# A decoder layer in float32: the next pair's transposes and three gate groups ahead of the output projection, and the softmax division behind attention

## The chip, the cores and the metric

One core of a Trainium2 chip runs the whole program in one launch. The metric is the time of an execution on the device in microseconds (us), as the median of several runs. Five engines work at once, each with an instruction queue of its own that it goes through in order: TensorE (PE, matmuls; its weight loads are shown apart as PEld), VectorE (DVE), ScalarE (ACT), GpSimd (POOL) and SyncE (SP, which issues the loads and stores). They are tied together by semaphores alone: an instruction waits until a counter has reached a value.

## What is computed

Sixteen batches of 256 rows of 512 values go through three residual blocks. Cut to what matters here:

```python
# 1. gated scan: an attention-free mixer
xn = layernorm(x)
r = silu(xn @ Wr); f = sigmoid(xn @ Wf); c = silu(xn @ Wc)
h = scan along the rows of  h[t] = f[t] * h[t-1] + (1 - f[t]) * c[t]
x = x + (r * rmsnorm(h) * ln_scale) @ Wo
# 2. cross attention over the channels, of a batch (input2 is the context ctx)
theta = theta_w @ input2 + b;  phi = phi_w @ layernorm(x) + b;  g = g_w @ layernorm(x) + b
p = softmax(theta.T @ phi)                 # 512 x 512, rows divided by their sums
t_x = (p @ g.T).T                          # 128 x 512
h = relu((t_x - mean) / sqrt(var + eps) * ln_gamma + ln_beta)   # mean and var over all of t_x
x = x + out_w @ h + out_b + input2
# 3. feed-forward with weights of -1, 0, 1
x = x + (layernorm(x) * ffn_gamma + ffn_beta) @ ternary(weight).T + bias
```

Matmuls keep nearly float32's precision: every operand is split into a high part (a copy in the matmul's type, `_hi`) and the rest (`_lo`), and a product is three matmuls: high by high, low by high, high by low.

## The kernel before

The batches go in eight pairs. Block 1 of a pair works on both batches at once (512 columns), blocks 2 and 3 on one batch after another. They are staged one pair apart: while block 1 of pair i runs, blocks 2 and 3 of pair i-1 do. In the code `back(i, 0)` and `back(i, 1)` are the two batches of pair i-1, here called the **first half** and the **second half**, and the **output projection** of pair i (`mix_out` on PE, `finish` on the others) comes behind both. Each engine has its own `back`, `finish` and `step`; the first pair and the last are written out around the loop, and behind it `back(PAIRS, 0)` and `back(PAIRS, 1)` run the last two batches with no block 1 beside them.

Block 1 of a pair on PE: `transpose_x` (16 transposes of the normalized x into four PSUM banks: Z0, Z1, Z2 and W4), and `gates`, 48 **chunks** of three matmuls. Four chunks make a group, one of 128 columns of one gate, in the order F0 C0 F1 C1 F2 C2 F3 C3 R0 R1 R2 R3; a group takes one of the three Z banks in turn, and the fourth group waits until the first has been read (a tanh on ACT for F, a tanh and a product on DVE, L1241, for C and R). Before the gates ACT copies each transposed bank to `xt_hi` (L676) and DVE subtracts to `xt_lo` (L1235).

The order on PE is written out by hand. `back` runs the steps of blocks 2 and 3: `projections` (g, phi, theta), `turn_g`, `scores` (L1026), `turn_prob` (16 transposes of the probabilities, L1050), `attend` (L1057), `mean_over` (L1067) and `second_over` (L1071; sums over partitions for mean and variance), `attn_out` (L1077), `turn_z` (L1090), `feed` (L1101, L1106). Between them it calls `fill(n)`, n chunks of gates; the numbers stand in a table:

```python
FILLS = ((6, 4, 6, 0, 4, 2, 4, 2, 2, 2, 0), (1, 0, 5, 1, 2, 1, 2, 2, 0, 1, 1))
WARM = ((13, 6, 14, 0, 6, 0, 10, 6, 0, 0, 0), (0, 0, 8, 0, 0, 5, 3, 12, 0, 1, 0))
```

One row for each half (32 and 16 chunks). Places 0 to 8 and 10 lie: ahead of the projections, ahead of the scores, ahead of turn_prob, ahead of attend, ahead of mean_over, ahead of second_over, ahead of attn_out, behind attn_out, ahead of feed, behind feed; place 9 is ahead of theta. Where there are no gates, `WARM` puts as many matmuls whose results are not used. `mix_out` multiplies the gated rows with Wo (48 matmuls, L955, L956, L960, waiting for ACT's copies L710 and DVE's L1309), in three parts: banks of rows 0 and 1, the sums of squares for the rms (L974), then the bank of row 2, `transpose_x` of the next pair, and the bank of row 3.

DVE's queue in a half: in the first the statistics of the next x (`stats_x` L1212, `shift_x` L1229) and C's first product (L1241), then low parts of phi, theta and g (L1392, L1397, L1402), the four row maxima of the scores (L1408), between and behind them the division: reciprocals of the row sums (L1412) and four scales of the probabilities (L1416); low parts of the transposed probabilities (L1437), the statistics of t_x straight from PSUM (L1442 to L1467), the residual (L1479), the mean of its rows, and (x - mean) * gamma (L1492), whose result PE transposes in `turn_z`. Between these stand the scan's steps. In the second half the scan goes up level by level on DVE (L339 to L353), at the top on POOL (L512 to L531), and down again on DVE (L379, L381), and the R products stand among the statistics. `finish` forms the rows for the projection (`mix`: L1291 to L1309, with R3's product in it), adds block 3's residual, takes the rms (L1375), adds block 1's residual (L1339) and makes the next pair's `xt_lo`.

ACT's queue has tanh, the exponentials with their row sums (L769), the high copies (`pt_high` L775, `z_high` two copies L793), the squares for variances (L720, L787) and the normalizations (L669, L727). POOL has the square roots (L476), part of the scan, and the sums that need no PSUM. SP's `load_x` for the next pair waits for `transpose_x` of the current one, as there is one buffer; each step of SP is in order: load x, then context, residual and store of each batch.

## Time and profile before

| | us |
|---|---|
| median of 3 runs | 858.7 (858.1 to 859.16) |
| profiled execution | 857.79 |
| its span, first to last instruction | 855.8 |
| PE busy | 753.3 (88%) |
| DVE busy | 688.3 (80%) |
| ACT busy | 425.1 (50%) |
| POOL busy | 390.8 (46%) |
| mean granted clock of PE | 0.975 of full speed |

The profiled execution is 2.0 us longer than its span. The profile names an instruction by line, engine, operation and tiles, and puts behind an idle time what ended it (`<-`). Matmuls overlap: a row's duration of 0.40 us is longer than the step from one start to the next. The granted clock is that of TensorE as the chip grants it, a mean over a stretch; it has two levels, 2.4 GHz (1.00) and 1.2 GHz (0.50).

### The profile page before, as it was taken

What the parts mean: (1) busy time and instruction counts of PE and PEld (TensorE: products, weight loads), DVE (VectorE), ACT (ScalarE), POOL (GpSimd) and SP (SyncE); (2) the same over time, 40 slices, a digit from 0 to 9 for tenths busy, and PEclk for the clock granted to TensorE, in tenths of its full rate; (3) what the DMA queues carried; (4) which work ended last, traced back from release to release, by engine and by line L of the source; (5) the groups of instructions that cost most, each with busy time, mean ns of one, the idle gap of its engine ahead of it and who ended that gap; (6) DMA issues with size and microseconds to landing.
All of it is one profiled execution on the core that took longest, in us unless ns stands there. A gap on an engine that the chain in (4) does not pass through costs nothing.

```text
span 855.8 us, 11462 instructions
## 1 busy us (share of the span) xinstructions
PE 753.3 (88%) x3392; PEld 582.4 (68%) x3392; DVE 688.3 (80%) x1399; ACT 425.1 (50%) x843; POOL 390.8 (46%) x486
## 2 busy tenths in 40 slices
PE   2978999889986999879997999879998899979986
PEld 2865777568764876657774777658766687747774
DVE  4896779887899779897798878997798957987774
ACT  4562666256634556336652566345563375424451
POOL 0266236642646317562366426463175623565131
PEclk9998999999999999999999999999999899998999
DMA  7603201130111302012011301013020100111010
GB/s 228 190 2 74 50 22 53 36 83 5 37 37 49 74 0 74 25 49 49 25 49 48 74 0 42 32 49 74 0 74 25 49 1 26 49 50 26 0 50 25
DMA packets 15478, 40.65 MB, mean 47 GB/s; under 512 B 3680, under 2 KB 4192, under 8 KB 15456
## 3 DMA queue, kind: packets, MB, share of 16 engines
q1 hardware_dynamic: 13808, 40.38, 17.4%
q10 hardware_dynamic: 1648, 0.01, 0.1%
q8 instruction: 10, 0.16, 0.1%
q14 instruction: 12, 0.10, 0.0%
HBM read 31.99 MB, written 8.39 MB: 47 GB/s over the span
## 4 chain that ended last, share of the span: by engine, by line
PE 34%; DVE 29%; issue 14%; POOL 13%; DMA 5%; ACT 2%; DVEq 1%; SPq 1%; POOLq 0%; ACTq 0%
DMA x_in<-in_x_dram 5%; PE z L939 5%; PE z L940 5%; PE z L943 5%; DVE prob L1416 2%; PE work L955 2%; DVE r L1304 2%; PE work L960 2%; POOL fin L583 2%; PE work L1050 2%; PE work L956 2%; DVE cs L381 2%; DVE cs L1263 2%; DVE tt L379 2%; POOL tt L516 2%
## 5 line engine op out<-in xcount | busy, mean ns | idle before, releaser
L476 POOL TENSOR_TENSOR per_row<-per_row,minus_half 128x2 f32<-128x2 f32 (+1 forms) x48 | 38.7, 805 | 136.8 <-DVE per_row L1349 57.7
L955 PE MATMUL work<-wo_hi,pt_hi 128*128 128x512 f32 x128 | 60.7, 474 | 31.9 <-ACT pt_hi L710 31.9
L487 POOL TENSOR_TENSOR gs<-gs,cs 128x256 f32<-128x256 f32 x32 | 30.5, 958 | 90.0 <-DVE cs L1241 90.0
L548 POOL TENSOR_TENSOR fs<-fs 128x512 f32<-128x512 f32 x24 | 51.6, 2148 | 36.1 <-ACT fs L707 33.8
L769 ACT ACTIVATE prob<-work,per_row 128x512 f32<-128x512 f32 x64 | 43.2, 687 | 32.0 <-DVE per_row L1408 32.0
L955 PEld LDWEIGHTS work<-wo_hi,pt_hi 128*128 128x128 f32 x128 | 27.8, 217 | 45.9 <-ACT pt_hi L710 36.2
L956 PE MATMUL work<-wo_lo,pt_hi 128*128 128x512 f32 x128 | 56.7, 443 | 0.0
L939 PE MATMUL z<-xt_hi,wr_hi 128*128 128x512 f32 x128 | 53.2, 415 | 1.7 <-DVE r L1241 0.8
L1437 DVE TENSOR_TENSOR pt_lo<-work,pt_hi 128x512 fp32r<-128x512 f32 x64 | 41.5, 684 | 16.1 <-ACT pt_hi L775 16.1
L939 PE MATMUL z<-xt_hi,wf_hi 128*128 128x512 f32 x128 | 52.3, 409 | 0.0
L939 PE MATMUL z<-xt_hi,wc_hi 128*128 128x512 f32 x128 | 51.6, 403 | 0.0
L779 ACT ACTIVATE th_hi<-gt 128x512 fp32r<-128x512 f32 x16 | 10.1, 631 | 83.2 <-DVE gt L1467 83.2
L940 PE MATMUL z<-xt_hi,wf_lo 128*128 128x512 f32 x128 | 50.7, 396 | 0.0
L943 PE MATMUL z<-xt_lo,wf_hi 128*128 128x512 f32 x128 | 50.7, 396 | 0.0
L940 PE MATMUL z<-xt_hi,wc_lo 128*128 128x512 f32 x128 | 50.4, 394 | 0.0
L943 PE MATMUL z<-xt_lo,wc_hi 128*128 128x512 f32 x128 | 50.4, 394 | 0.0
L940 PE MATMUL z<-xt_hi,wr_lo 128*128 128x512 f32 x128 | 50.4, 394 | 0.0
L943 PE MATMUL z<-xt_lo,wr_hi 128*128 128x512 f32 x128 | 50.2, 392 | 0.0
L495 POOL TENSOR_TENSOR tt<-fs,cs 128x256 f32<-128x256 f32 x32 | 31.1, 973 | 34.9 <-DVE cs L1241 24.0
L707 ACT ACTIVATE fs<-cs 128x512 f32<-128x512 f32 x32 | 19.9, 622 | 54.1 <-DVE cs L1299 54.1
L960 PE MATMUL work<-wo_hi,pt_lo 128*128 128x512 f32 x128 | 45.3, 425 | 0.0
L583 POOL TENSOR_TENSOR fin<-res,bias_bc 128x512 f32<-128x512 f32 x32 | 45.0, 1429 | 0.0
(193 smaller groups left out, 2352.7 us busy)
## 6 DMA issues: line engine op xcount, KB each, us to landing
x_in<-in_x_dram SPq DMA_DIRECT2D x16, 512.0 KB, 6.7
res<-in_x_dram SPq DMA_DIRECT2D x32, 256.0 KB, 3.8
cx<-in_ctx_dram SPq DMA_DIRECT2D x32, 256.0 KB, 3.8
out_dram<-fin SPq DMA_DIRECT2D x32, 256.0 KB, 3.2
prob<-in_L_attn_Wf_dram SPq DMA_DIRECT2D x1, 1024.0 KB, 9.6
res<-in_L_attn_Wr_dram SPq DMA_DIRECT2D x1, 1024.0 KB, 13.4
prob<-in_L_ffn_weight_dram SPq DMA_DIRECT2D x1, 1024.0 KB, 5.6
res<-in_L_attn_Wo_dram SPq DMA_DIRECT2D x1, 1024.0 KB, 5.5
```

What stands on the lines that cost most here:

```text
L476: pool.tensor_tensor(out_ap, in_ap, minus_half[:, 0:width], ALU.pow).then_inc(done, 1)
L495: pool.tensor_tensor(product, fb, ca, ALU.mult).then_inc(up0_t, 1)
L548: pool.tensor_tensor(fs[:, 0, :], fs[:, 0, :], fs[:, e, :], ALU.add).then_inc(hsq_done, 1)
L583: pool.tensor_tensor(fin[:, s, :], res[:, b * ST + s, :], bias_bc[:, :], ALU.add)\
L769: act.activation(prob[:, k, :], SC[k][:, :], ACT.Exp, bias=nmax[:, k:k + 1], accum_out=rsum[:, k:k + 1]).then_inc(exp_done, 1)
L939: pe.matmul(bank[:, :], w_hi[m][:, k, cut], xt_hi[:, k, :], start=(k == 0), stop=False)
L940: pe.matmul(bank[:, :], w_lo[m][:, k, cut], xt_hi[:, k, :], start=False, stop=False)
L943: mm = pe.matmul(bank[:, :], w_hi[m][:, k, cut], xt_lo[:, k, :], start=False, stop=(k == KT - 1))
L955: pe.matmul(Y[q][:, :], rh_hi[:, k, cut], wo_hi[:, k, :], start=(k == 0), stop=False)
L956: pe.matmul(Y[q][:, :], rh_hi[:, k, cut], wo_lo[:, k, :], start=False, stop=False)
L960: mm = pe.matmul(Y[q][:, :], rh_lo[:, k - 1, q * P:(q + 1) * P], wo_hi[:, k - 1, :], start=False, stop=(k == KT))
L1437: dve.tensor_tensor(pt_lo[:, k, :], W[k][:, :], f32(pt_hi[:, k, :]), ALU.subtract)\
```

## The change

1. `transpose_x` of pair i+1 leaves `mix_out` and stands in the second half of pair i: two banks ahead of `second_over`, two ahead of `attn_out`. A Z bank is free when the R product that reads it is done, W4 when the new product on t_x is done. ACT's copies and DVE's subtractions go along.
2. The first 12 chunks of pair i+1 (F0, C0, F1) leave the first half and stand in the second half of the pair before: four behind `attn_out`, three ahead of `feed`, five behind it (`NEXT`). Their tanh and C0's product stand in `finish`. The first half keeps 20 chunks; the 16 of the second all stand ahead of `mean_over`, since the R products must be done before the transposes. Without a next pair 36 matmuls without use stand in place of the 12 chunks.
3. The probabilities stay undivided. Behind the exponentials DVE takes one reciprocal of all four row sums; PE, inside `attend`, transposes it, spread over 128 columns, into a bank (`turn_rinv`, four transposes); ACT copies that to `rinv_bc`; and behind attention DVE multiplies t_x by it, from PSUM into `gt`, ahead of the statistics.
4. (x - mean) for block 3 is made on ACT (`centre_c`, two activations ahead of the squares); gamma is applied per partition behind the transposes, in ACT's high copies (now four of 256 columns) and in DVE's low parts (four). Gamma's load is a small one on ACT's queue in place of a broadcast on SP's.
5. At the start the transposes, low parts and 12 chunks of pair 1, and the bias sum, come ahead of DVE's last scan levels and of the first output projection, in place of 10 matmuls without use.

```diff
+                act.wait_ge(rinv_t, n + 1)
+                need(act, t_x_done, n)
+                act.activation(rinv_bc[:, :], W[0][:, :], ACT.Copy).then_inc(rinv_bc_done, 1)
...
+            def centre_c(n, b):
+
+                for s in range(ST):
                     act.wait_ge(c_mean_done, n * ST + (s + 1))
-                    need(act, c_sq_done, n * ST + s)
-                    act.activation(gt[:, :], res[:, b * ST + s, :], ACT.Square, bias=c_mean[:, s:s + 1], scale=-1.0,
-                                   accum_out=c_ve[:, s:s + 1]).then_inc(c_sq_done, 1)
+                    act.activation(fz[:, s, :], res[:, b * ST + s, :], ACT.Identity, bias=c_mean[:, s:s + 1])\
+                       .then_inc(zg_done, 1)
...
-                    act.activation(cz_hi[:, c * D:(c + 1) * D], w[:, :], ACT.Copy).then_inc(z_hi_done, 1)
+                    for k in range(2 * c, 2 * c + 2):
+                        at = k * ST * P
+                        act.activation(cz_hi[:, at:at + ST * P], w[:, at - c * D:at - c * D + ST * P], ACT.Copy,
+                                       scale=gamma_c[:, k:k + 1]).then_inc(z_hi_done, 1)
...
                 rh_high(t)
+                if load_next:
+                    gate_c(t + 1, 0)
                 ctx_high(t * 2)
                 if load_next:
-                    xt_high(t + 1, range(0, 2))
+                    gate_f(t + 1, 0)
                 square_b(t * 2, 0)
                 if load_next:
-                    xt_high(t + 1, range(2, KT))
+                    gate_f(t + 1, 1)
                 norm_f(t * 2, 0)
                 fx_high(t * 2, 0)
                 square_b(t * 2 + 1, 1)
...
                 proj_high(n, b)
+                if first:
+                    gate_c(i, 1)
                 if b == 0:
                     norm_f(n + 1, 1)
                 g_high(n)
+                if first:
+                    gate_f(i, 2)
+                if second:
+                    gate_r(i, 0)
                 softmax(n)
                 if first:
-                    gate_f(i, 1)
+                    gate_c(i, 2)
                 if second:
-                    gate_r(i, 0)
+                    gate_r(i, 1)
                 pt_high(n)
-                if first:
-                    gate_c(i, 1)
+                if second:
+                    gate_r(i, 2)
+                    gate_r(i, 3)
                 if b == 0:
                     fx_high(n + 1, 1)
                 if first:
-                    gate_f(i, 2)
-                if second:
-                    gate_r(i, 1)
+                    gate_f(i, 3)
+                if second and load_next:
+                    xt_high(i + 1, range(0, 2))
                 relu_high(n)
-                if first:
-                    gate_c(i, 2)
-                    gate_f(i, 3)
-                if second:
-                    gate_r(i, 2)
+                if second and load_next:
+                    xt_high(i + 1, range(2, KT))
+                centre_c(n, b)
                 square_c(n, b)
                 z_high(n)
...
+            def transpose_x(t, tiles):
                 pe.wait_ge(xn_done, t * QT + QT)
-                need(pe, r_done, t * KT)
-                for k in range(KT):
-                    if k == KT - 1:
-                        need(pe, m_ve_done, t)
+                for k in tiles:
+                    if k < KT - 1:
+                        need(pe, r_done, t * KT + (k + 2 - KT) if not isinstance(t, int) or t > 0 else 0)
+                    else:
+                        need(pe, t_x_done, t * 2 - 2)
...
-                mix_part(t, range(ST, QT - 1))
-                if next_x:
-                    transpose_x(t + 1)
-                mix_part(t, range(QT - 1, QT))
+                mix_part(t, range(ST, QT))
...
+            def turn_rinv(n):
+
+                pe.wait_ge(rinv_done, n + 1)
+                for k in range(KT):
+                    mm = pe.transpose(W[0][:, k * P:(k + 1) * P], rinv[:, k:k + 1].to_broadcast([P, P]), ident[:, :])
+                mm.then_inc(rinv_t, 1)
...
+                    if j == 1:
+                        turn_rinv(n)
...
-            pe.wait_ge(r_done, KT)
-            keep_warm(10)
-            mix_out(0, True)
-
-
-            FILLS = ((6, 4, 6, 0, 4, 2, 4, 2, 2, 2, 0), (1, 0, 5, 1, 2, 1, 2, 2, 0, 1, 1))
-
+            pe.wait_ge(bias_done, 1)
+            transpose_x(1, range(KT))
+            gates(1, 0, EARLY)
+            mix_out(0)
+
+
+            FILLS = ((6, 2, 4, 0, 2, 1, 2, 1, 1, 1, 0), (2, 1, 6, 3, 2, 0, 0, 0, 0, 2, 0))
+            NEXT = (0, 0, 0, 0, 0, 0, 0, 4, 3, 0, 5)
...
                 mean_over(n)
                 fill(fills[5])
+                turn_next(range(0, 2))
                 second_over(n)
                 fill(fills[6])
+                turn_next(range(2, KT))
                 attn_out(n)
                 fill(fills[7])
+                fill_next(7)
                 if b == 0:
                     pe.wait_ge(fx_lo_done, (n + 1) * ST + ST)
                     project_high(4, 2, fh)
                     project_low(4, 2, fl, g_mm)
                 turn_z(n)
                 fill(fills[8])
+                fill_next(8)
                 feed(n)
                 fill(fills[10])
+                fill_next(10)
...
+                if load_next:
+                    gate_c(t + 1, 0)
...
+            def row_norm(n):
+                dve.wait_ge(exp_done, n * KT + KT)
+                dve.reciprocal(rinv[:, :], rsum[:, :]).then_inc(rinv_done, 1)
...
-                dve.bn_stats(t_raw[:, :], W[4][:, :]).then_inc(t_raw_done, 1)
+                dve.wait_ge(rinv_bc_done, n + 1)
+                dve.tensor_tensor(gt[:, :], W[4][:, :], rinv_bc[:, :], ALU.mult).then_inc(t_x_done, 1)
+                dve.wait_ge(t_x_done, n + 1)
+                dve.bn_stats(t_raw[:, :], gt[:, :]).then_inc(t_raw_done, 1)
...
+                for k in range(KT):
+                    at, w = k * ST * P, W[3] if k < 2 else W[0]
+                    dve.wait_ge(z_hi_done, n * KT + 2 * (k // 2 + 1))
+                    dve.scalar_tensor_tensor(out=cz_lo[:, at:at + ST * P], in0=w[:, at % D:at % D + ST * P],
+                                             scalar=gamma_c[:, k:k + 1], in1=f32(cz_hi[:, at:at + ST * P]),
+                                             op0=ALU.mult, op1=ALU.subtract).then_inc(z_lo_done, 1)
...
+            dve.wait_ge(bias_mm, 1)
+            dve.wait_ge(wide_here, 16 * 3)
+            dve.tensor_tensor(bias_bc[:, :], W[4][:, :], bias_bc[:, :], ALU.add).then_inc(bias_done, 1)
+            xt_low(1, range(KT))
...
                 g_low(n)
                 if first:
                     up0_left(i, 0)
+                    gate_c(i, 1)
                 softmax(n)
+                if first:
+                    up0_left(i, 1)
                 if second:
-
+                    gate_r(i, 0)
                     up_product_c(dve, i, 2)
                     up_left(i, 2)
+                    row_norm(n)
                     pt_low(n, [0])
                     up_product_f(dve, i, 2)
                     pt_low(n, [1])
...
                     up_left(i, 3)
                     up_product_f(dve, i, 3)
                     up_join(dve, i, 3)
+                    gate_r(i, 1)
                 else:
+                    row_norm(n)
                     pt_low(n)
                 if first:
-                    gate_c(i, 1)
-                    up0_left(i, 1)
+                    gate_c(i, 2)
                 t_mean(n)
+                if second:
+                    gate_r(i, 2)
                 t_second(n)
+                if second:
+                    gate_r(i, 3)
                 t_var(n)
-                if second:
-                    gate_r(i, 0)
                 if b == 0:
                     fx_low(n + 1, [0])
+                if second and load_next:
+                    xt_low(i + 1, [0])
                 t_norm(n)
                 if b == 0:
                     fx_low(n + 1, [1])
-                if second:
-                    gate_r(i, 1)
+                if second and load_next:
+                    xt_low(i + 1, [1])
                 relu_low(n)
-                if second:
-                    gate_r(i, 2)
                 if first:
-                    gate_c(i, 2)
+                    up0_left(i, 2)
+                if second and load_next:
+                    xt_low(i + 1, [2])
                 residual_2(n, b)
                 stats_c(n, b)
+                if second and load_next:
+                    xt_low(i + 1, [3])
```

## Rows read from the trace of the kernel before

**Rows 1.** the page: busy time by engine; the chain that ended last.
```profile
PE 753.3 (88%) x3392; PEld 582.4 (68%) x3392; DVE 688.3 (80%) x1399; ACT 425.1 (50%) x843; POOL 390.8 (46%) x486
...
PE 34%; DVE 29%; issue 14%; POOL 13%; DMA 5%; ACT 2%; DVEq 1%; SPq 1%; POOLq 0%; ACTq 0%
```

**Rows 2.** windows: us, busy of PE, PEld, DVE, ACT, POOL, clock, DMA.
```profile
288.74:332.00 43.26, 42.60 (x200) 34.15 (x199) 34.23 (x74) 28.35 (x55) 15.76 (x16) 1.00 0.13 31
332.00:367.90 35.90, 30.96 (x139) 22.42 (x137) 32.06 (x62) 13.22 (x28) 22.43 (x38) 1.00 0.14 44
367.90:388.24 20.34, 16.25 (x73) 12.39 (x73) 17.45 (x36) 9.71 (x19) 10.47 (x7) 0.92 0.24 62
```

**Rows 3.** line L1375: instructions, duration in ns, first and last start in us.
```profile
L1375 DVE TENSOR_SCALAR per_row<-work x8: 160/163/163, 82.5 to 779.1; 128x4 f32<-128x4 f32 x8
```

**Rows 4.** PE's timeline, first half: start us, us, what [wait before].
```profile
302.08 0.47 PE L1026 MATMUL work<-ph_hi,th_hi 128*128 128x512 f32 x1 [0.18 <-DVE ph_lo L1392]
...
309.10 1.91 PE L1050 MATMUL work<-ident,prob 128*128 128x128 f32 x16
...
316.37 0.28 PE L1067 MATMUL work<-t_s,avg 128*128 128x1 f32 x2
...
331.98 0.40 PE L939 MATMUL z<-xt_hi,wr_hi 128*128 128x512 f32 x1
332.22 0.40 PE L940 MATMUL z<-xt_hi,wr_lo 128*128 128x512 f32 x1
```

**Rows 5.** timeline of DVE in the same pair.
```profile
293.90 2.48 DVE L1212 BATCH_NORM_STATS2 a_raw<-x_in 128x6 f32<-128x512 f32 x4 [0.81 <-DMA x_in<-in_x_dram]
...
298.25 2.35 DVE L1229 SCALAR_TENSOR_TENSOR per_row<-a_mv,per_row 128x4 f32<-128x4 f32 x1 [1.22 <-POOL per_row L476]
...
351.63 0.70 DVE L1442 BATCH_NORM_STATS2 t_raw<-work 128x6 f32<-128x512 f32 x1
...
363.02 0.42 DVE L379 TENSOR_TENSOR tt<-fs,cs 128x248 f32<-128x248 f32 x1 [1.52 <-POOL cs L381]
...
365.08 1.47 DVE L379 TENSOR_TENSOR tt<-fs,cs 128x504 f32<-128x504 f32 x1
```

**Rows 6.** groups by line: xcount | busy us, mean ns | idle before.
```profile
L727 ACT ACTIVATE tt<-res,per_row 128x512 f32<-128x512 f32 x32 | 24.4, 809 | 14.9 <-DVE per_row L1355 14.9
...
L787 ACT ACTIVATE gt<-res,per_row 128x512 f32<-128x512 f32 x32 | 23.2, 724 | 33.5 <-issue 18.8 <-DVE per_row L1488 13.2
...
L1241 DVE SCALAR_TENSOR_TENSOR r<-r,z 128x512 f32<-128x512 f32 x32 | 21.6, 678 | 0.0
...
L692 ACT ACTIVATE gs<-fs 128x256 f32<-128x256 f32 x32 | 13.4, 419 | 1.0
```

**Rows 7.** timeline of PE, the last batch.
```profile
831.06 1.97 PE L1050 MATMUL work<-ident,prob 128*128 128x128 f32 x16 [1.25 <-DVE prob L1416]
```

**Rows 8.** PE's timeline, second half of that pair.
```profile
345.83 1.97 PE L1050 MATMUL work<-ident,prob 128*128 128x128 f32 x16 [0.71 <-DVE prob L1416]
...
348.33 0.39 PE L1057 MATMUL work<-pt_hi,g_hi 128*128 128x512 f32 x1
...
356.83 0.50 PE L1077 MATMUL work<-th_hi,pj_hi 128*128 128x512 f32 x1 [0.61 <-ACT th_hi L779]
...
371.15 0.50 PE L955 MATMUL work<-wo_hi,pt_hi 128*128 128x512 f32 x1 [3.10 <-ACT pt_hi L710]
```

**Rows 9.** windows behind quiet spells of PE, columns as rows 2.
```profile
163.50:167.30 3.80, 3.53 (x9) 2.79 (x10) 3.16 (x6) 0.70 (x2) 2.68 (x4) 0.60 0.19 42
...
362.50:366.30 3.80, 3.22 (x13) 2.33 (x14) 3.25 (x6) 0.62 (x2) 2.74 (x4) 1.00 0.20 50
370.80:376.50 5.70, 5.35 (x16) 3.83 (x16) 5.70 (x11) 3.49 (x7) 4.66 (x2) 0.70 0.06 14
```

**Rows 10.** timeline of DVE, the start.
```profile
67.43 0.42 DVE L379 TENSOR_TENSOR tt<-fs,cs 128x248 f32<-128x248 f32 x1 [3.96 <-POOL cs L381]
```

**Rows 11.** timeline of PE, the start.
```profile
62.65 3.67 PE L1144 MATMUL work<-wq,fin 128*128 128x512 f32 x8 [0.78 <-ACT wq L838]
```

114 lines of the change are left out of this document (41 added, 73 removed).

## The prediction

> **What bounds the kernel now.** I began with the page: TensorE (PE) is busy 88% of the span and VectorE (DVE) 80%, but the chain that ended last is only 34% PE, 29% DVE and 13% POOL, with 14% in which nothing shown was waited for [rows 1]. So the work hops between engines, and a share of busy time doesn't say what a change is worth. Next I cut one steady pair into three stretches [rows 2]. In the first half (batch b=0) PE is busy 42.60 of 43.26 us: there the gate matmuls of the pair, 32 chunks of three, fill every wait, and PE is the bound. In the second half PE is busy 30.96 of 35.90 us and in the output projection 16.25 of 20.34, at a mean clock of 0.92; there DVE is the fuller engine (32.06 of 35.90, 17.45 of 20.34). The mark that I measure from is L1375, which runs once per pair: 8 times from 82.5 to 779.1 us, so a pair takes (779.1-82.5)/7 = 99.5 us [rows 3]. In the timeline of PE a matmul starts every 0.23 us, so a chunk is 0.69 us, twelve are 8.3 us [rows 4].
>
> **What the change takes off, adds and moves.** From the stretch where PE is full it takes 12 chunks; with the 16 transposes from the output projection they go to the second half's waits. I follow the wait that ends last through one pair and give each event as "earlier by".
>
> First half. Today DVE waits 0.81 us for the load of x before its statistics, and the 128x4 shift after them takes 2.35 us while POOL adds ctx (298.25) [rows 5]. The load now waits for transposes done half a pair sooner, and DVE has left the last gate product out of its way (0.6 us of 0.678, its neighbours overlap) [rows 6]. SP's queue is in order: the load stands behind the store of fin, so it goes out in the projection, and lands before DVE asks. Scores: earlier by 0.8+0.6 = 1.4. PE will be there sooner. Behind the mark (82.5+2x99.5 = 281.5 in this pair) its own queue holds 24 row products, nine chunks, 18 projection matmuls and four transposes, 69 x 0.23 + 0.4 = 16.3 us, so it is ready at 297.8, and the scores at 302.08 less 1.4 make it wait 2.9 us for DVE [rows 4]. One gate product (0.6) now stands ahead of the row maxima; the division (four scales, four reciprocals) goes, one reciprocal stays behind (PE waited 1.25 us for the last scale in the last batch, where nothing covers it; I take 1.0) [rows 7]. Transposes of the probabilities (309.10): earlier by 1.4-0.6+1.0 = 1.8. Four transposes of the inverse add 0.45 to attention (16 take 1.91), the product with it 0.7 on DVE (as L1241, PSUM by SBUF); two chunks fewer ahead of the mean (316.37) give back 1.4, one fewer behind it 0.5: 2.55 [rows 4, 6]. Then the FFN's input: today DVE makes (x-mean)*gamma twice beside ACT's squares. Now ACT centres twice (as L727, 0.81, overlapped some 0.75), squares twice (as L787, 0.72 and the read of the sum), and copies in four halves (as L692, 0.42), all in one queue [rows 6]: some 4 us to the first two copies, about what PE's two fill chunks ahead of the FFN made of it; I take 0 here. The half ends (331.98) earlier by **2.6** of the 8.3 us of PE time removed; the rest is PE waiting.
>
> Second half. To the transposes of the probabilities it took 13.85 us (331.98 to 345.83), 7 chunks among them. With 11 chunks, 24 other matmuls and four transposes it is 57 x 0.23 + 0.4 = 13.5 us without a wait: earlier by 2.95 [rows 4, 8]. Two more chunks ahead of attention (348.33) cost 1.4, the inverse 0.45, the product 0.7, of which 0.4 was DVE's lateness at 351.63: 0.8. Two products of the R gates (0.68 each) now stand inside the statistics, the first nearly covered by PE's mean, the second not: 0.7 later. attn_out (356.83) is earlier by 0.1 only [rows 5, 6, 8]. POOL's square root stands in its queue ahead of half the scan's top levels; it is due no later than today, so the scan's end that DVE waits 1.52 us for (363.02) stays; if the root slipped, all behind it would slip by as much. ACT's centring (1.5) stands ahead of its squares and copies, which ran beside DVE's product until now, and the copies are four: they end some 1.7 us later behind the means. DVE had that much room, as it waited for POOL (363.02) and ran the scan level first; its low parts, and the last scan level behind them (365.08), come **0.2 later** (0 to 1.7) [rows 5, 6]. The mix behind that level is DVE's, and without the R product 0.6 shorter. Net of a pair: 0.2-0.6 = -0.4 us. The 16 transposes and 12 chunks lie in PE's waits: the 3.10 us ahead of 371.15 go [rows 8], and I charge nothing for them there; without that cover they would cost 1.7+8.3. The four x copies on ACT and subtractions on DVE lie in waits for POOL's root and for each other. One small load more stands in ACT's queue and one broadcast less in SP's, both at the start and long before their use: nothing.
>
> The clock. After attention PE now has two chunks, then only two one-column products, 16 transposes and waits until attn_out: some 5.6 us. Today a quiet spell of 2 to 3 us ends with the granted clock down: 0.70 over 370.8 to 376.5 after the 3.10 us wait, and in an earlier pair 0.60 over 163.5 to 167.3, after a spell that has eight transposes in it, while the same place of a later pair kept 1.00 [rows 9]. That is the 1.2 GHz level for part of the stretch, and the spells alternate between the two places. Longer than both, the new spell should lower it in nearly every pair. At half the clock the six matmuls of attn_out take 0.23 more each, 1.4 us if all are hit, of which I take 1.0 on the path through residual and centring. Its bounds are 0 and 1.4. Pair: -0.4+1.0 = **+0.6**.
> The Trainium skill says ("TensorE: Matmul & The Clock Gate", Part 4: PE-mode transpose) that transposes do not count as PE-busy for the clock. The row at 163.5 agrees: eight transposes in the spell did not hold it. If they held it, the sum would be the 860.5 of the first rival.
>
> The ends. At the start the transposes and low parts of pair 1 and the bias now come ahead of the scan's last levels on DVE, which starts them at 67.43, after waiting for POOL [rows 10]. The bias matmuls (eight from 62.65 on) end at 66.3 [rows 11]; bias 0.7, transposes 1.8, last copy and subtraction 1.3, handing over 0.3: 70.4, **+3.0**. The twelve chunks run meanwhile, 8.3 us behind the transposes, about when the mix needs PE. Bounds: 2, and 7 if the clock is low. The last pair with gates has no x statistics, so its first half isn't held by DVE: 2.5 better than a steady pair, **-1.9**. The two last batches have no gates and nothing to hide behind: inverse 0.45, product 0.7, centring 1.45 each = +2.6, less the division: 0.1 in the first (PE's warm matmuls end as late), 1.0 in the second [rows 7]: **+4.1**.
>
> Sum: 3.0 + 6 x 0.6 - 1.9 + 4.1 = +8.8 us. The profiled execution took 857.79 us (span 855.8 and 2.0 around it), 0.9 under the median of the runs; 857.8+8.8 = 866.6, 858.7+8.8 = 867.5. I forecast **867 us**.
>
> **The rivals.**
> (a) The clock holds in the second half. For: it kept 1.00 in some spells [rows 9]. Then a pair is -0.4 and the sum 7 us less: 860.5, at the edge of no change. (The rule above speaks against it.)
> (b) Faster: PE, not DVE, is what the first half waits for. If low phi (L1392) is ready when PE has run its chunks, 16.3 us behind the mark instead of some 19, the wait ahead of the scores goes, everything behind moves up, and PE is full again. Price 2.7 in six pairs, 16 us: 851; with the clock held as well 844. It decides from about 17.5 us down. For: PE is full there now [rows 2]. Against: the 2.35 us shift stays behind POOL's addition [rows 5].
> (c) Slower still: the 2.9 us wait ahead of the scores lowers the clock in the first half too; 12 score matmuls cost up to 2.8 more; 2 in each of six pairs: 879. The 3.10 us spell that lowered it is close [rows 8, 9].
> (d) The change fills PE and moves nothing: the next pair's third bank or its low parts come late, and the gates ahead stall before the FFN; 1 to 2 us a pair, 874 to 881. Against: XT's last low part is due before the fourth chunk.
>
> **How the numbers follow.** The forecast has 0.38, (a) 0.17, (b) 0.28, (c) and (d) together 0.17. (b) is as high as that because I take every row's order and place from another schedule: an error of 1.5 us in a pair is 10 us in the sum. About 0.2% (1.7 us) is what a measurement can tell from no change. Of (a) 0.10 is no change, 0.04 faster and 0.03 slower; (b) is faster, the rest slower: faster 0.28+0.04 = 0.32, same 0.10, slower 0.38+0.17+0.03 = 0.58. Range **844 to 880**: from (b) with the clock held to (c); some 0.12 is left out below and 0.06 above. The forecast's own range is 862 to 873.
>
> **What would show it.** Right: the distance of two marks near 100; PE idle ahead of L1026 in the first half, put down to low phi; no wait of DVE for x; a spell before L1077 in the second half with the clock low behind it; no long wait before L955; the centring on ACT ahead of the squares; the last batches 2 us longer. Wrong: a first half shorter by 5 us or more, or a distance of the marks under 98 or over 102.

## The result, and the profile after

The changed kernel takes **861.65 us** (median of 20 runs, 859.37 to 864.62) against 858.65 (20 runs, 856.91 to 860.03) on the same chip: ratio **1.0037 [1.0027, 1.0047]**, slower by 3.0 us. The forecast was 867, slower by 8.8. The side was right, the size was not. The profiled execution took 860.34 us, its span is 858.5 where it was 855.8.

On the page of the changed kernel DVE has lost 47 us of work (688.3 to 641.1) and ACT has 38 more (425.1 to 462.7); the chain's shares of the two moved the same way (29% to 21%, 2% to 12%). But the largest single item of the chain is the line of POOL that adds up squares, L552 (L548 before): it took 51.6 us of POOL's time before and takes 62.3 now.

```profile
PE 764.2 (89%) x3482; PEld 601.1 (70%) x3482; DVE 641.1 (75%) x1303; ACT 462.7 (54%) x923; POOL 390.0 (45%) x486
...
PE 34%; DVE 21%; issue 18%; POOL 13%; ACT 12%; DVEq 1%; DMA 1%; ACTq 0%; POOLq 0%; SPq 0%
POOL fs L552 7%; PE z L959 3%; PE z L960 3%; PE z L963 3%; DVE res L1495 2%; PE work L1125 2%; PE work L1065 2%; ACT gt L791 2%; PE work L1130 2%; ACT prob L771 2%; PE work L975 2%; DVE a_raw L1252 2%; PE work L976 1%; DVE gt L1483 1%; ACT prob L798 1%
...
L552 POOL TENSOR_TENSOR fs<-fs 128x512 f32<-128x512 f32 x24 | 62.3, 2597 | 42.4 <-ACT fs L709 40.2
```

The mark (L1375 before, L1408 now) cuts the execution as [rows 3] did. These are five of its eight rows in DVE's timeline: start, duration, and in brackets how long DVE waited and for what. Before, in the pair of the prediction, that wait was 0.29 us.

```profile
83.87 0.16 DVE L1408 TENSOR_SCALAR per_row<-work 128x4 f32<-128x4 f32 x1 [3.70 <-PE work L992]
183.49 0.16 DVE L1408 TENSOR_SCALAR per_row<-work 128x4 f32<-128x4 f32 x1 [2.62 <-PE work L992]
281.98 0.16 DVE L1408 TENSOR_SCALAR per_row<-work 128x4 f32<-128x4 f32 x1 [2.37 <-PE work L992]
382.19 0.16 DVE L1408 TENSOR_SCALAR per_row<-work 128x4 f32<-128x4 f32 x1 [2.96 <-PE work L992]
...
778.65 0.16 DVE L1408 TENSOR_SCALAR per_row<-work 128x4 f32<-128x4 f32 x1 [2.40 <-PE work L992]
```

All profiles of the study, cut at these marks (start = first mark; six = mean of the six steady pairs; last = the seventh distance, the last pair with gates; end = from the last mark to the end of the span):

| kernel | median us | ratio to before | start | six | last | end |
|---|---|---|---|---|---|---|
| before | 858.65 | | 82.49 | 99.60 | 99.01 | 76.68 |
| changed | 861.65 | 1.0037 [1.0027, 1.0047] | 83.87 | 99.36 | 98.59 | 79.85 |
| changed, no sum of squares | 844.39 | 0.9847 [0.9822, 0.9871] | 84.34 | 97.18 | 95.56 | 79.92 |
| before, no sum of squares | 845.23 | 0.9851 [0.9832, 0.9870] | 81.35 | 98.40 | 97.23 | 76.73 |
| changed, matmuls in the second half's spell | 860.52 | 1.0021 [1.0005, 1.0037] | 87.94 | 98.63 | 95.93 | 82.97 |
| changed, matmuls ahead of L992 | 864.42 | 1.0062 [1.0038, 1.0086] | 88.22 | 99.34 | 96.85 | 82.01 |
| changed, division undone | 849.16 | 0.9907 [0.9874, 0.9940] | 83.68 | 97.41 | 98.61 | 80.64 |
| changed, division and centring undone | 851.00 | 0.9924 [0.9904, 0.9944] | 83.59 | 98.51 | 95.84 | 76.90 |
| changed, sum on PE | 852.12 | 0.9938 [0.9917, 0.9959] | 84.97 | 98.03 | 96.71 | 79.93 |
| before, sum on PE | 852.40 | 0.9936 [0.9913, 0.9958] | 82.97 | 98.81 | 98.09 | 78.27 |
| division undone, sum on PE | 835.82 | 0.9754 [0.9736, 0.9772] | 83.36 | 96.10 | 95.28 | 78.74 |
| and last centrings on DVE | 837.04 | 0.9753 [0.9732, 0.9773] | 87.06 | 96.13 | 94.69 | 77.46 |
| and matmuls in both spells | 836.86 | 0.9758 [0.9737, 0.9780] | 85.33 | 96.46 | 94.16 | 77.44 |
| last centrings on DVE, and matmuls in the start | 834.02 | 0.9713 [0.9693, 0.9732] | 83.15 | 96.10 | 94.72 | 78.92 |

So the 2.7 us of span are +1.38 (start), 6 x -0.24 (steady pairs), -0.42 (last pair) and +3.17 (end). The steady pairs are not alike, though: 99.62, 98.49, 100.21, 99.67, 99.13, 99.07. Four windows of the changed kernel show why. Columns as [rows 2]; the first is the output product of attention in the pair of 98.49 us, the second the same place one pair on, the third the last pair, the fourth just behind a mark.

```profile
255.50:263.50 8.00, 6.04 (x33) 4.93 (x34) 6.36 (x15) 3.91 (x8) 5.76 (x18) 1.00 0.06 19
354.00:362.00 8.00, 6.04 (x24) 4.82 (x24) 6.36 (x15) 2.85 (x7) 5.75 (x18) 0.79 0.00 0
752.10:760.10 8.00, 5.95 (x15) 4.71 (x16) 3.47 (x9) 2.43 (x4) 6.25 (x19) 0.57 0.06 15
282.00:286.00 4.00, 4.00 (x11) 3.17 (x12) 3.03 (x7) 1.84 (x4) 3.52 (x3) 0.60 0.78 200
```

The granted clock, the column ahead of the last two, is 1.00 where the whole stretch had PE's upper level (2.4 GHz) and less where a part had the lower (1.2 GHz). Ahead of the first three places PE had waited and done little but transposes, ahead of the fourth it had waited for POOL. At the output product the clock held in one pair of six. The mean of the other five is 99.54 (99.07 to 100.21), so its fall cost 1.05 us on average. The pair that held (mark at 183.49) is the one in which the rest of the change can be read without that fall. Behind the mark the clock fell in every pair, this one too; the forecast did not name that. DVE's timeline in it, the rows that answer to [rows 5]:

```profile
195.17 2.47 DVE L1252 BATCH_NORM_STATS2 a_raw<-x_in 128x6 f32<-128x512 f32 x4 [0.39 <-issue]
199.52 2.34 DVE L1269 SCALAR_TENSOR_TENSOR per_row<-a_mv,per_row 128x4 f32<-128x4 f32 x1 [1.22 <-POOL per_row L480]
...
248.83 0.69 DVE L1450 TENSOR_TENSOR pt_lo<-work,pt_hi 128x512 fp32r<-128x512 f32 x1
252.07 0.69 DVE L1456 TENSOR_TENSOR gt<-work,rinv_bc 128x512 f32<-128x512 f32 x1 [0.84 <-PE work L1083]
252.80 0.69 DVE L1458 BATCH_NORM_STATS2 t_raw<-gt 128x6 f32<-128x512 f32 x1
...
264.08 0.42 DVE L383 TENSOR_TENSOR tt<-fs,cs 128x248 f32<-128x248 f32 x1 [1.68 <-POOL cs L385]
...
265.36 1.66 DVE L1516 SCALAR_TENSOR_TENSOR cz_lo<-work,cols,cz_hi 128x256 fp32r<-128x256 f32 x4 [0.33 <-ACT cz_hi L806]
266.93 0.68 DVE L383 TENSOR_TENSOR tt<-fs,cs 128x504 f32<-128x504 f32 x1
267.65 1.65 DVE L385 TENSOR_TENSOR cs<-tt,cs 128x504 f32<-128x504 f32 x1
269.34 0.89 DVE L1331 TENSOR_TENSOR tt<-fs,cs 128x128 f32<-128x128 f32 x4
...
275.90 2.39 DVE L1349 TENSOR_TENSOR pt_lo<-r,pt_hi 128x512 fp32r<-128x512 f32 x2
278.21 1.40 DVE L1525 SCALAR_TENSOR_TENSOR fin<-work,per_row,fin 128x512 f32<-128x512 f32 x2
```

And PE's, for [rows 4] and [rows 8]: scores, probabilities, mean, output product of attention.

```profile
202.74 0.47 PE L1041 MATMUL work<-ph_hi,th_hi 128*128 128x512 f32 x1 [1.30 <-DVE ph_lo L1421]
209.18 1.97 PE L1065 MATMUL work<-ident,prob 128*128 128x128 f32 x16 [0.58 <-ACT prob L771]
216.35 0.38 PE L1091 MATMUL work<-t_s,avg 128*128 128x1 f32 x2 [0.58 <-DVE t_s L1463]
...
244.80 1.91 PE L1065 MATMUL work<-ident,prob 128*128 128x128 f32 x16
...
258.53 0.50 PE L1101 MATMUL work<-th_hi,pj_hi 128*128 128x512 f32 x1 [0.99 <-ACT th_hi L784]
```

Take the mark off and compare with the pair of the prediction (mark at 281.48). Scores at 19.25 against 20.60, first probabilities at 25.69 against 27.62, second at 61.31 against 64.35. The end of the scan (DVE's wait for POOL) comes at 80.59 against 81.54, DVE's last row of the pair (L1525, L1512 before) ends at 96.12 against 99.22. The mark follows at 98.49 and 99.51. DVE is done 3.1 us sooner and the mark comes 1.0 sooner; the 2.37 us wait in the mark's row is the rest.

Two rows of POOL's timeline and one of PE's show what it waits for. First the changed kernel: three additions in 8.07 us, up to 280.83, which is 97.34 behind the mark; PE's one-column products L992, which make the mark's operand, waited 1.82 us for them.

```profile
272.76 8.07 POOL L552 TENSOR_TENSOR fs<-fs 128x512 f32<-128x512 f32 x3 [4.00 <-ACT fs L709]
282.23 1.02 POOL L480 TENSOR_TENSOR per_row<-per_row,minus_half 128x4 f32<-128x4 f32 x1 [1.39 <-DVE per_row L1408]
```

```profile
280.89 1.06 PE L992 MATMUL work<-avg,fs 128*128 128x1 f32 x8 [1.82 <-POOL fs L552]
```

The kernel before, POOL's row, then PE's products and DVE's rows of the same stretch: there the additions were done at 378.23 (96.75), the products started without a wait, and DVE was the late one. Its L1304 takes 1.77 us beside them and two of L1309 take 2.36, where each takes 0.68 alone.

```profile
371.69 6.54 POOL L548 TENSOR_TENSOR fs<-fs 128x512 f32<-128x512 f32 x3 [4.00 <-ACT fs L707]
```

```profile
380.00 0.95 PE L974 MATMUL work<-avg,fs 128*128 128x1 f32 x8
```

```profile
375.32 1.77 DVE L1304 TENSOR_TENSOR r<-r,cs 128x512 f32<-128x512 f32 x1
377.01 2.36 DVE L1309 TENSOR_TENSOR pt_lo<-r,pt_hi 128x512 fp32r<-128x512 f32 x2
379.30 1.40 DVE L1512 SCALAR_TENSOR_TENSOR fin<-work,per_row,fin 128x512 f32<-128x512 f32 x2
380.99 0.16 DVE L1375 TENSOR_SCALAR per_row<-work 128x4 f32<-128x4 f32 x1 [0.29 <-PE work L974]
```

### The profile page after: what moved, and what is told of

Same layout as the page of the kernel before. It is cut to its first block, busy times and chain, and to the rows that moved or that the text cites. A ratio compares the mean times of both kernels' runs of the same rounds, so it can differ in the third digit from the quotient of the medians.

```text
span 858.5 us, 11670 instructions
## 1 busy us (share of the span) xinstructions
PE 764.2 (89%) x3482; PEld 601.1 (70%) x3482; DVE 641.1 (75%) x1303; ACT 462.7 (54%) x923; POOL 390.0 (45%) x486
## 4 chain that ended last, share of the span: by engine, by line
PE 34%; DVE 21%; issue 18%; POOL 13%; ACT 12%; DVEq 1%; DMA 1%; ACTq 0%; POOLq 0%; SPq 0%
POOL fs L552 7%; PE z L959 3%; PE z L960 3%; PE z L963 3%; DVE res L1495 2%; PE work L1125 2%; PE work L1065 2%; ACT gt L791 2%; PE work L1130 2%; ACT prob L771 2%; PE work L975 2%; DVE a_raw L1252 2%; PE work L976 1%; DVE gt L1483 1%; ACT prob L798 1%
## 5 line engine op out<-in xcount | busy, mean ns | idle before, releaser
L552 POOL TENSOR_TENSOR fs<-fs 128x512 f32<-128x512 f32 x24 | 62.3, 2597 | 42.4 <-ACT fs L709 40.2
L480 POOL TENSOR_TENSOR t_s<-t_s,minus_half 128x1 f32<-128x1 f32 x16 | 11.9, 745 | 129.9 <-DVE t_s L1478 129.9
L975 PE MATMUL work<-wo_hi,pt_hi 128*128 128x512 f32 x128 | 57.9, 453 | 0.0
L798 ACT ACTIVATE prob<-res,per_row 128x512 f32<-128x512 f32 x32 | 21.4, 716 | 49.5 <-DVE per_row L1504 49.5
L685 ACT ACTIVATE fs<-z 128x512 f32<-128x512 f32 x32 | 18.9, 591 | 48.1 <-PE work L992 28.0
L777 ACT ACTIVATE pt_hi<-work 128x512 fp32r<-128x512 f32 x64 | 33.1, 603 | 17.6 <-PE work L1065 17.6
L1125 PE MATMUL work<-wq,cz_hi 128*128 128x512 f32 x128 | 33.4, 403 | 9.2 <-ACT cz_hi L806 9.2
```

The source lines that it names most:

```text
L480: pool.tensor_tensor(out_ap, in_ap, minus_half[:, 0:width], ALU.pow).then_inc(done, 1)
L552: pool.tensor_tensor(fs[:, 0, :], fs[:, 0, :], fs[:, e, :], ALU.add).then_inc(hsq_done, 1)
L777: act.activation(pt_hi[:, k, :], W[k][:, :], ACT.Copy).then_inc(pt_hi_done, 1)
L975: pe.matmul(Y[q][:, :], rh_hi[:, k, cut], wo_hi[:, k, :], start=(k == 0), stop=False)
L1125: pe.matmul(W[1 + s][:, :], cz_hi[:, at:at + P], wq[:, k, :], start=(k == 0), stop=False)
```

## The experiments

Three questions were open: does POOL's sum hold the mark, does the clock cost what was charged, and which part of the change costs or gains.

**The sum of squares.** First it was taken out of both kernels. The edit, the same in both:

```diff
-                sum_sq(t)
...
-                pe.wait_ge(hsq_done, t * (KT - 1) + (KT - 1))
+                pe.wait_ge(sq_done, t * KT + KT)
```

> The changed kernel without POOL's three additions of squares per pair (the mean square is taken from the first quarter of the features alone, so this part of the mean is left out). Theory S (POOL's sum sets the mark in the changed kernel): in the profile DVE ends its mix 1.4 us behind L1525, 97.2 us behind the mark, and PE its matmuls at 96.8, but the one-column products start at 98.5 when POOL's sum ends; without the sum they start at about 97.0 and the mark comes 1.5 us sooner, 7 x 1.5 = 10.5 us: about 851 us. If POOL's additions also slow DVE's products beside them (L1349 took 2.40 us for two), up to 1 us more in a pair: 844. Rival (what DVE and PE do sets the mark, the sum only ends beside it): within 2 us of the changed kernel, 860 to 862.

> The kernel before without POOL's three additions of squares per pair (the same part of the mean left out). Theory S: there DVE sets the mark (its last row L1512 ends 99.2 us behind it, the mark follows at 99.5, POOL's sum ends at 96.8), so the sum is not waited for; but DVE's L1304 and L1309 beside the additions take 1.77 and 2.36 us for what takes 0.68 and 1.3 alone, so some 2 us of a pair go by that: 845 us. Against the changed kernel without the sum it is then slower by the R product, 0.6 in a pair, or about equal where the clock takes that back. Rival (additions on POOL do not slow DVE): no change, 858 to 859.

Measured: 844.39 us (0.9847 [0.9822, 0.9871]) and 845.23 (0.9851 [0.9832, 0.9870]); theory S holds and its rival falls in both. Without the sum, in the changed kernel's third steady pair, DVE's two last low parts take 1.47 us instead of 2.39 and the mark waits 1.18 us:

```profile
371.87 1.47 DVE L1340 TENSOR_TENSOR pt_lo<-r,pt_hi 128x512 fp32r<-128x512 f32 x2
373.25 1.41 DVE L1516 SCALAR_TENSOR_TENSOR fin<-work,per_row,fin 128x512 f32<-128x512 f32 x2
375.83 0.16 DVE L1399 TENSOR_SCALAR per_row<-work 128x4 f32<-128x4 f32 x1 [1.18 <-PE work L983]
```

That line over the whole execution, durations in ns as least, median and most; no low part is longer than 693:

```profile
L1340 DVE TENSOR_TENSOR pt_lo<-r,pt_hi x32: 676/683/693, 76.3 to 759.1; 128x512 fp32r<-128x512 f32 x32
```

In the changed kernel the same line and POOL's additions show both sides:

```profile
L1349 DVE TENSOR_TENSOR pt_lo<-r,pt_hi x32: 682/689/1611, 74.3 to 773.3; 128x512 fp32r<-128x512 f32 x32
...
L552 POOL TENSOR_TENSOR fs<-fs x24: 1259/1552/4978, 74.6 to 776.2; 128x512 f32<-128x512 f32 x24
```

One addition takes from 1.26 to 4.98 us for the same work. The two engines hold each other up: before, DVE paid the more, now POOL does. That the missing R product is what lengthened POOL's first addition (L1241, which reads PSUM, stood among DVE's rows that read SBUF alone) is argued from the order of the rows and not shown.

Then the sum was moved to PE, with nothing left out (`sq` are the halves of the tiles cz_hi and cz_lo).

```diff
-                    act.activation(fs[:, e, :], cs[:, e, :], ACT.Square).then_inc(sq_done, 1)
+                    act.activation(sq[e], cs[:, e, :], ACT.Square).then_inc(sq_done, 1)
...
-                    mm = pe.matmul(W[4][:, q:q + 1], fs[:, 0, q * P:(q + 1) * P], avg[:, 0:1], start=True, stop=True)
+                    for e in range(KT):
+                        mm = pe.matmul(W[4][:, 2 * q:2 * q + 2], sq[e][:, q * P:(q + 1) * P], avg_r[:, :],
+                                       start=(e == 0), stop=(e == KT - 1))
```

> The changed kernel with the sum of squares on PE: ACT writes the four squares, rounded for one pass of PE, into the FFN's input tiles, and 16 products of two columns add up all four; POOL adds nothing. Nothing is left out. Theory S, with what the runs without the sum showed (844.4 and 845.2 us): POOL's additions neither hold the mark nor slow DVE's mix, and the products cost PE what 16 small weight loads cost, 1.5 to 2 us where four took 1.0 to 1.6: 845 to 850. Rival (that gain came with the part left out, as fewer products wait for the last square): 854 to 860.

> The kernel before with the same sum of squares on PE. Theory S: as without the sum, the changed kernel and the one before are then equal within 2 us, since what the change takes off DVE's mix no longer ends behind POOL, and the clock and the ends take it back: 845 to 851. Rival (the change has a gain that POOL's sum alone hides): the changed one is then faster by 0.6 us or more in each of seven pairs, 4 us.

Measured: 852.12 and 852.40. Both miss the range of theory S (845 to 850 and 845 to 851), by 2.1 and 1.4 us, and the first misses its rival's (854 to 860) by 1.9. The two kernels are level, as theory S said, so with the sum out of the way the change is worth nothing. The trace has what is missing to the run without a sum (7.7 us): from the start of the products to the mark it took 0.98 us there (374.85 to 375.83), and with the 16 products 1.87 (181.39 to 183.26), 0.9 us at each of eight marks.

**The clock.** Matmuls of constants were put where PE waits.

```diff
+                if b and with_gates:
+                    warm(1, 3)
                 mean_over(n)
...
                 second_over(n)
                 fill(fills[6])
+                if b and with_gates:
+                    warm(1, 4)
                 turn_next(range(2, KT))
+                if b and with_gates:
+                    warm(1, 4)
                 attn_out(n)
```

> The changed kernel with 11 matmuls of constants (3, 4, 4) in PE's waits of the second half's quiet spell, between attention and the attention's output product. Clock theory: the granted clock fell there to about 0.79 over 8 us in five of six steady pairs and held at 1.00 in one, and that one pair was 98.5 us long where the others took 99.1 to 100.2; so the clock holds, five pairs are 1.0 us shorter and the last gated pair (0.57) 1.5: 855 us. Rival (the one short pair differs by something else, or transposes in the spell let the clock fall all the same): no change, or slower by what the 11 matmuls delay, 0 to 1 us in each of seven pairs: 861.5 to 868.

Measured: 860.52 us; in the time that is inconclusive, 1.1 us under the changed kernel. The profile tells more. The clock held in all seven pairs at that place:

```profile
60.00:70.00 10.00, 8.44 (x24) 4.36 (x23) 3.59 (x6) 1.74 (x4) 5.71 (x15) 0.65 0.61 157
258.40:266.40 8.00, 7.94 (x41) 6.09 (x41) 6.39 (x15) 3.91 (x8) 5.76 (x18) 1.00 0.05 16
356.90:364.90 8.00, 7.93 (x41) 6.09 (x42) 6.34 (x15) 3.92 (x8) 5.75 (x18) 1.00 0.06 19
751.70:759.70 8.00, 7.51 (x37) 6.20 (x38) 4.03 (x13) 4.74 (x11) 5.86 (x18) 1.00 0.23 66
```

The first four pairs took 98.47, 98.52, 98.44 and 98.48, the length of the one pair that had held by itself, and the last pair 95.93 instead of 98.59. Charged with the clock's fall were 1.0 us a pair, and that is what it costs there. The last pair is shorter by 2.7, but two falls are gone in it, as the clock held behind its mark too: its scores come 16.45 us behind the mark instead of 18.02, so 1.6 us are that fall's and 1.1 the output product's. What ate the gain is in the first row: in this execution the clock fell in the start, and the first mark came at 87.94 instead of 83.87, and the end was 3.1 longer with the clock low in three places.

```diff
                 mix_part(t, range(ST))
+                warm(4, 7)
                 pe.wait_ge(hsq_done, t * (KT - 1) + (KT - 1))
```

> The changed kernel with 7 matmuls of constants ahead of the one-column products behind the mix, where PE waits 1.7 us for POOL. In every pair the granted clock is 0.50 to 0.66 in the 4 us behind the mark, where the kernel before had 1.00. Theory of the record (the first half waits for DVE, and PE has room): the clock may hold, PE reaches the scores some 2 us sooner and waits for low phi that much longer: within 3 us of the changed kernel, 859 to 862. Rival (PE is what the first half waits for): 1 to 2 us in each of seven pairs, 848 to 855. If the clock falls all the same: no change.

Measured: 864.42 us, slower than both readings allowed. The clock behind the mark held, and in the first four pairs it fell 20 us later instead, at the scores; the pair from 187.45 to 286.73:

```profile
187.40:191.40 4.00, 4.00 (x19) 3.22 (x19) 3.06 (x7) 1.75 (x4) 3.54 (x3) 1.00 0.72 203
207.40:212.40 5.00, 5.00 (x16) 3.90 (x16) 4.35 (x8) 4.25 (x12) 0.73 (x1) 0.66 0.00 0
```

So filling one spell can move the fall to another. With the second half's clock held, pairs with the fall behind the mark took 98.5, those with it at the scores 98.9 (two of the run before) and 99.25 (three of this one, which has seven matmuls more): behind the mark it had been the cheaper by 0.4 to 0.75. The six steady pairs took 99.34 us in the mean, as in the changed kernel (99.36), and the last pair 1.7 less; what makes this execution longer is the start (88.22, where the clock fell) and the end (82.01).

PE is not what the first half waits for, or the 24 row products at full clock would have paid. The scores come 19.2 us behind the mark with the clock low behind it and with it held; only PE's wait for low phi grows, from 1.30 in the row above to

```profile
206.69 0.47 PE L1042 MATMUL work<-ph_hi,th_hi 128*128 128x512 f32 x1 [2.53 <-DVE ph_lo L1427]
```

**The parts.** The division was put back ahead of the transposes; then the centring was put back on DVE as well.

```diff
-                    if j == 1:
-                        turn_rinv(n)
...
-                act.activation(rinv_bc[:, :], W[0][:, :], ACT.Copy).then_inc(rinv_bc_done, 1)
...
-                dve.tensor_tensor(gt[:, :], W[4][:, :], rinv_bc[:, :], ALU.mult).then_inc(t_x_done, 1)
...
+                dve.tensor_scalar(prob[:, k, :], prob[:, k, :], rinv[:, k:k + 1], None, ALU.mult)\
+                   .then_inc(prob_done, 1)
```

> The changed kernel with one part undone: softmax is divided ahead of the transposes again (four reciprocals and four scales on DVE), and the transposed inverse, its copy and the product behind attention are gone. Theory of the record (the terms 0.45 + 0.7 less 1.0 in a half, 1.2 in all in the two last batches): steady pairs within 0.3 us of the changed kernel, the last two batches 1.2 shorter: 858 to 862. Rival (the relief of DVE, four scales of 0.48 and three reciprocals of 0.15 a half, is what made the steady pairs shorter than forecast): 1 to 2 us more in each of seven pairs, less 1.2: 867 to 875.

> The changed kernel with two parts undone: the division as above, and the centring for the FFN with gamma on DVE again (two products of 0.85 a half; ACT copies in two pieces). What is left is the next pair's transposes and gate groups ahead, and the order of the gate products. Theory of the record (centring on ACT costs 0.2 in a steady second half and 1.45 in each of the two last batches): against the run without the division alone, 3 us less in the last batches, steady pairs within 0.3: 855 to 859. Rival (DVE's load decides the second half): 1.5 us more in each pair: 866 to 875.

Measured: 849.16 us without the division, 851.00 without both. Both readings of the first miss: what was called theory left out that it had itself priced 1.15 us of a steady second half, and the rival has the wrong sign. The last low part of the probabilities, the statistics and the residual in a second half of the run without the division (mark at 277.83, clock down only behind the mark, as in the pair shown above):

```profile
343.11 0.69 DVE L1452 TENSOR_TENSOR pt_lo<-work,pt_hi 128x512 fp32r<-128x512 f32 x1
...
345.83 0.70 DVE L1457 BATCH_NORM_STATS2 t_raw<-work 128x6 f32<-128x512 f32 x1 [0.33 <-PE work L1071]
...
353.11 0.75 DVE L1494 SCALAR_TENSOR_TENSOR res<-work,cols,cx 128x512 f32<-128x512 f32 x1 [0.27 <-PE work L1091]
```

Low part at 65.28 behind the mark against 65.34 with the change: in the second half the division behind attention saved nothing ahead of the transposes, as PE's chunks end last there. Statistics at 68.00 against 69.31, residual 75.28 against 76.69, mark 97.20 against 98.49: the inverse and the product cost 1.3 us, and all of it reaches the mark. In the first half DVE's last scale does end last ahead of the transposes, which come 26.72 behind the mark and 25.69 with the change:

```profile
304.55 1.97 PE L1060 MATMUL work<-ident,prob 128*128 128x128 f32 x16 [1.66 <-DVE prob L1446]
```

The inverse and the product give that 1.0 us back: the statistics start 31.48 behind the mark and 31.64 with the change, even. The rest of the 1.95 us per pair is the clock: without the division it fell ahead of the output product of attention in one steady pair of six, with it in five. The wait for the scales also covers a fall at the scores: pairs with it took 97.23 and 97.19 in this run, where the wait shrank to 0.39 and 0.31, and those without it 96.92 and 97.20.

The centring is worth 98.51 - 97.41 = 1.1 us of a steady pair (98.3 against 97.2 in the pairs without a fall in the second half), and costs 0.9 in each of the two last batches (from the residual to the FFN's last rows 8.41 us on ACT, 7.48 on DVE, 7.42 in the kernel before). In the medians the two runs are 1.8 us apart and their intervals overlap, so that the centring pays as a whole is not shown. What is left, the prefetch alone, is 6.6 us faster than the kernel before on the same chip (857.55).

**Together.** Division undone and sum on PE:

> The changed kernel without the division behind attention, and with the sum of squares on PE. Theory: the two are apart (the division lengthens the second half ahead of the mix, the sum holds the mark behind it), so their gains add: 849.2 and 852.1 against 861.65 for the changed kernel, 12.5 + 9.5 = 22 less: 840 us. Rival (both take away the same wait, or the granted clock gives one back, as a spell that is gone only moves the fall to the next): 846 to 850.

Measured: 835.82 us (0.9754 [0.9736, 0.9772]); the gains add, and 4 us more. In the steady pairs they add exactly (1.95 + 1.33 = 3.28, measured 3.26); the rest stands in the start, the last pair and the end of this one execution. Then the centring of the two last batches went to DVE (`tensor_scalar` with the negative mean, two of 0.48 us):

> As the run before it, with the centring of the two last batches on DVE, which has nothing else there (two additions of a column, 0.48 each by the scales' rows, instead of two of 0.75 on ACT ahead of its squares). Theory: from the residual to the FFN's last row a last batch took 8.41 us with the centring on ACT and 7.42 with it on DVE; 1.0 to 1.3 less in each of the two: 2.0 to 2.6 us less than the run before it. Rival (the four copies with gamma on ACT, not the centring, are what takes longer): under 1 us.

Measured: 837.04, no difference in the time: the 2.0 to 2.6 us are missed. In the profile a last batch is 0.7 us shorter (from the residual to the FFN's last rows 7.72 instead of 8.41; the end 77.46 instead of 78.74), and the clock fell in the start (87.06 against 83.36), which hides it.

> As the run before it, with matmuls of constants in both of PE's spells that are left: 8 ahead of the scores of the first half, and 3, 4 and 4 in the second half between attention and its output product. Theory (the clock falls in whichever spell comes, and costs 0.5 us ahead of the scores and 1.0 in the second half): with both filled it falls nowhere, 0.5 to 1.0 in each of seven pairs: 3 to 6 us less than the run before it. Rival (it falls in yet another place, or the matmuls delay what they stand ahead of): no change, to 4 us more.

Measured: 836.86. The clock held from mark to mark in all seven pairs, and the steady ones are longer, 96.46 instead of 96.13: the matmuls delay what stands behind them by more than the clock had cost. The rival holds. In the run before there had been little to win: its pairs with a fall at the scores took 96.00, 95.98 and 95.92, one with no fall 95.95, and the dear fall in the second half came in one steady pair of six (97.27).

```diff
+            warm0(2, 12)
             pe.wait_ge(pj_lo_done, 2)
...
+            warm0(4, 3)
             pe.wait_ge(beta_done, KT)
```

> As the run with POOL's sum on PE, softmax divided ahead and the last centrings on DVE, with matmuls of constants in the start as well: 12 in PE's wait of 3.0 us for DVE ahead of the transposes of the FFN's weight, and 3 ahead of the bias. In the profiles so far the start took 83.4 to 83.9 us where the granted clock held from 50 to 70 us (changed kernel, without the division, sum on PE) and 87.1 to 88.2 where it fell to 0.63 to 0.66 from 60 to 70. Theory (the clock's fall there costs the start up to 4 us in some executions): the start is 83.4 in the profile, and the median lies 1 to 3 us under the run without them: 834 to 836, with the last centrings' 1.3 us then seen in the median. Rival (the clock falls there all the same, as the weight's transposes follow the matmuls): start at 85 to 87, 836 to 838.

Measured: **834.02 us** (0.9713 [0.9693, 0.9732]), 3.0 under the run without them and 1.8 under the one before that, with five executions each; the first mark is at 83.15 and the window that had 0.65 above has 1.00:

```profile
60.00:70.00 10.00, 8.81 (x38) 5.51 (x37) 7.06 (x13) 2.49 (x5) 5.68 (x15) 1.00 0.66 153
```

It is the fastest kernel of the study, 25 us under the one before.

## Why the prediction was right or wrong

**Right: the first half.** Scores earlier by 1.35 (1.4 forecast), probabilities by 1.93 (1.8), the end of the half by 2.85 (2.6). PE's wait for low phi is 1.30, not 2.9, as PE ran at the lower clock behind the mark; where the upper level held a row shows 2.53. **Right: the second half up to the output product.** Probabilities earlier by 3.04 (2.95), and inverse and product 1.3 (1.15). The prices were right, the 1.0 us for the last scale in the first half too; not drawn from them was that the division behind attention gains nothing in a steady pair: in the first half the inverse and the product give the 1.0 back, in the second PE sets the transposes and there is nothing to gain.

**Right: the clock.** It fell in five pairs of six, at 1.05 us where 1.0 was charged: 0.87 a pair. The Trainium skill's rule that transposes do not count as PE-busy ("TensorE: Matmul & The Clock Gate", Part 4: PE-mode transpose) fits these five falls, and with 11 matmuls among the 16 transposes the clock held; but the runs do not show the rule, as with the same 16 transposes the clock held in one pair of six here, and in five of six with the division undone. Rival (a), the clock that holds, is thereby the smaller case, and its 860.5 lies near the measured time by accident.

**Wrong: the last pair, -1.9.** It is -0.42. Without the clock the forecast was -2.9, and -3.1 is measured where the clock held throughout. Charged was the fall at the output product (1.0; measured 1.1). Not charged was the one behind the mark: it costs a steady pair nothing, as DVE holds the scores, but in the last pair, without x statistics, PE sets them, and they come 1.6 us later for it.

**Wrong: "the scan's end ... stays" and "its low parts, and the last scan level behind them, come 0.2 later".** In the pair without the clock the scan's end is 0.95 earlier, the low parts 0.53 earlier, and the mix starts at 85.85 instead of 86.79. POOL's root comes 0.3 earlier (72.98 against 73.29), and what stands behind it on POOL is shorter by the rest. The step counted POOL's instructions and not what DVE does beside them: before, DVE's two products with gamma ran beside POOL's top levels, and POOL's instructions of 56 columns took 0.66 us there, two of them; now 0.34. The scan level that ran beside POOL's sum for the FFN (1.47 and 1.66 us before) has one long instruction instead of two (0.68, 1.65). That the centring on DVE was in POOL's way is shown by the two runs that differ in the centring with gamma alone: with it on DVE these two instructions take 0.46 us in the mean and the last one on POOL, of 120 columns (L383), 0.67; with it on ACT 0.34 and 0.51.

**Wrong: "The mix behind that level is DVE's, and without the R product 0.6 shorter".** DVE's mix is 2.2 us shorter, but the mark gains 0.1: POOL's sum ends last now. The runs without the sum show that it holds the mark and, as shares of the time before, costs the changed kernel 16 us and the other 13. The rows were in the profile (L1304 and L1309 beside L548), and I took the long ones for DVE's work. The Trainium skill has the rule ("SBUF — State Buffer", Who interferes with whom): a DVE instruction with two SBUF inputs and a GpSimd one that reads SBUF block each other, whichever comes second waits. The rows agree: 0.68 to 1.61 us on DVE, 1.26 to 4.98 on POOL. Here the gain on one of the two engines was handed to the other.

Both errors together are the step that failed most: -0.4 for the chain of a pair was forecast, -1.0 to -1.1 is measured (98.49 and 98.44 to 98.52 against 99.60), 4 of the 6 us between forecast and result; the first (1.1 us too little) is in part cancelled by the second (0.5 too much). Of the other terms the start was 1.6, the end 0.9 and the clock of the six pairs 0.8 too high, the last pair 1.5 too low. **The start** was taken at +3.0 and is +1.38 in the profile: the bias was taken to end at 66.3 as before, and ended at 64.31, mostly as the clock held in that execution (the transposes ahead of it took 1.97 us instead of 3.58): the 66.3 was a row at the lower clock, and the lower bound of 2 was too high. Where the clock fell the start is 4 us longer, within the bounds given. **The end** is +3.17 for +4.1: the centring costs 0.9 in a batch, not 1.45. Of the rivals, (b) is refuted: with PE at full clock behind the mark its wait for low phi grows to 2.5 us, and the scores come no sooner. (c)'s place was right in other kernels of the study, where the clock does fall at the scores, though not in the changed one; its 2 us a pair were too much: 0.4 to 0.75 by the pairs above, and nothing with the division undone. (d) doesn't show: in the whole execution the gates waited three times for low parts of x, 0.9 us in all.

## What to carry to other kernels

Before costing an instruction that leaves an engine, look at the longest and the shortest duration of its neighbours: where the same tile takes 0.68 and 1.61 us, another engine may be in its way, and the gain can go to that one. Cost the parts of a change each for itself: this one bundled a prefetch and a centring that together gain 8 us with a division that costs 11 to 12. And where filling one spell of PE moves the fall of the granted clock to the next, ask which fall is covered by a wait for another engine: one behind the mark or at the scores cost nothing where DVE ended last all the same, and only the dear one is worth filling.

## What was not expected of the hardware

The same spell of PE doesn't always end with the clock down: in two kernels with the same start the first mark came at 83.36 and at 87.06 us. Twelve matmuls in one wait of 3.0 us there, and three ahead of the bias, took 3.0 us off the median, more than the same trick gained in seven pairs (1.1). And one and the same addition of 128x512 on POOL takes from 1.26 to 4.98 us; in the pair shown the longest ran beside DVE's rows L1344 and L1349, which read two tiles of SBUF, and the shortest behind the last of them.
